# Scores stage of a graph network: the product with the attention vectors as a fourth pipeline stage, and the transposes of h in the second half of another bank

## What was changed

The product s becomes the first work of a fourth stage: it is done one turn later, between hT and qv of the pair behind it. The leak moves to the start of VectorE's next turn, and scale moves ahead of the copies of qv. On ScalarE the two copies of s and the two normalisations are put singly between the other steps. hT goes to the unused second half of `first[l]`; the wait for the copy of s moves from hT to qv.

```diff
-            piped(v, 3, [(1, "statistics"), (2, "qv"), (1, "scale"), (0, "y"), (2, "z")], run, link, ...)
+            piped(v, 4, [(3, "z"), (1, "statistics"), (1, "scale"), (2, "qv"), (0, "y")], run, link, ...)
...
-                if name == "h":
-                    a.wait_ge(S["scale"], k + 1)
-                    a.sem_inc(T["passed_a"], 1)
-                    for l in range(PAIR):
+                for l in range(PAIR):
+                    if name == f"h {l}":
+                        a.wait_ge(S["scale"], k + 1)
+                        a.sem_inc(T["passed_a"], 1)
                         normalise(nc, N, x, h, k, l).then_inc(S["h"], 1)
-                for l in range(PAIR):
                     if name == "hT":
                         a.wait_ge(S["hT"], mark(k, l))
-                        nc.scalar.activation(hT[l][:, :], second[l][:, 1, :], ACT.Copy).then_inc(S["hTk"], 1)
+                        nc.scalar.activation(hT[l][:, :], first[l][:, 1, :], ACT.Copy).then_inc(S["hTk"], 1)
...
-                    if name == "s":
+                    if name == f"s {l}":
...
-            piped(a, 3, [(2, "hT"), (2, "qv"), (1, "root"), (2, "z"), (1, "h"), (2, "s")], run)
+            piped(a, 4, [(2, "hT"), (3, "s 0"), (1, "root"), (3, "s 1"), (1, "h 0"), (2, "qv"), (1, "h 1"), (2, "z")], run)
...
                     if name == "hT":
-                        if not (isinstance(k, int) and k == 0):
-                            p.wait_ge(S["sk"], mark(k - 1, l))
                         p.wait_ge(S["h"], mark(k, l))
                         for b in range(GB):
-                            last = nc.tensor.transpose(second[l][:, 1, b * P:(b + 1) * P], h[l][:, b * P:(b + 1) * P], ident)
+                            last = nc.tensor.transpose(first[l][:, 1, b * P:(b + 1) * P], h[l][:, b * P:(b + 1) * P], ident)
                         last.then_inc(S["hT"], 1)
                     if name == "qv":
                         p.wait_ge(S["hTk"], mark(k, l))
+                        if not (isinstance(k, int) and k == 0):
+                            p.wait_ge(S["sk"], mark(k - 1, l))
...
-            piped(p, 3, [(1, "yT"), (2, "hT"), (2, "qv"), (2, "z"), (2, "s")], run)
+            piped(p, 4, [(1, "yT"), (2, "hT"), (3, "s"), (2, "qv"), (2, "z")], run)
```

More of the change, by code:

```diff
@@ L1234, in run @@
                                                        ALU.mult, ALU.max).then_inc(S["leak"], 1)
-            piped(v, 3, [(1, "statistics"), (2, "qv"), (1, "scale"), (0, "y"), (2, "z")], run, link, PAIR + NORM_STATISTICS + NORM_SCALE + PAIR)
+            piped(v, 4, [(3, "z"), (1, "statistics"), (1, "scale"), (2, "qv"), (0, "y")], run, link, PAIR + NORM_STATISTICS + NORM_SCALE + PAIR)
         @block.scalar
```

## The computation

```python
x = x + L0(h)                                # residual of layer 0 (its batch norm is applied here)
h = jnp.maximum(_layernorm(x), 0.0)
Xq = (h @ W_lin.T).reshape(bt, n, 4, 32)
Xv = (h @ W_val.T).reshape(bt, n, 4, 32)     # used later
e = jnp.einsum('behd,hd->beh', leaky_relu(Xq[:, src] + Xq[:, dst], 0.2), a)
```

## Where the time went without the edit

| what | value |
|---|---|
| median of three runs | 2227.36 us |
| profiled execution's own time; its span | 2230.03 us; 2228.3 us |
| busy over the span: PE, DVE, ACT | 83%, 75%, 54% |
| 920 to 960 us (inside the stage's loop): PE busy, DVE busy, ACT busy, granted clock | 37.22, 28.00, 27.78 us of 40; 1.00 |
| 900 to 1060 us, PE waits at the product s (L1309) for the leak (L1233) | 7.9 us, 11 times (its weight load: 20.1 us, 22 times) |
| 900 to 1060 us, PE waits at the transposes of h (L1291) for the copy of s (L1271) | 2.9 us, 12 times |
| mean of one ScalarE copy of qv: L1260, L1261 | 385 ns, 378 ns |
| mean of one ScalarE copy of s (L1271), of one z copy (L1265) | 998 ns, 1025 ns |

### Its profile

The page is one execution under the profiler, slowest core; times in us unless marked ns, Lnnn a source line. Parts: engine busy times, 40 slices in busy tenths (PEclk is TensorE's granted clock), DMA queues, the critical chain, the costliest instruction groups (busy, mean ns, idle before and its releaser), DMA issues. The chain is left out here.

```text
span 2228.3 us, 35322 instructions
## 1 busy us (share of the span) xinstructions
PE 1840.0 (83%) x9135; PEld 1430.8 (64%) x9135; DVE 1672.2 (75%) x6963; ACT 1210.9 (54%) x2947; POOL 116.9 (5%) x335
## 2 busy tenths in 40 slices
PE   3688898898767764999558999998698999999898
PEld 3566666676523322555346777776488888888888
DVE  5899999999898887777565555564577777777776
ACT  1255555555356652666425555555466666666665
POOL 0001101111000000000020111110000000000000
PEclk7555555555589996999879999999799999999998
DMA  4200000000000000000000000000201101100100
GB/s 115 58 1 0 0 0 0 0 0 0 1 1 1 1 1 1 3 2 2 11 1 29 19 19 19 19 19 29 76 1 38 38 1 39 38 20 20 38 20 20
DMA packets 29401, 38.97 MB, mean 17 GB/s; under 512 B 2749, under 2 KB 21886, under 8 KB 28030
## 3 DMA queue, kind: packets, MB, share of 16 engines
q1 hardware_dynamic: 29310, 37.88, 5.2%
HBM read 20.57 MB, written 17.30 MB: 17 GB/s over the span
## 5 line engine op out<-in xcount | busy, mean ns | idle before, releaser
L1728 ACT ACTIVATE ls_g<-ls_gates,ls_lbias 128x256 f32<-128x256 f32 (+2 forms) x624 | 304.7, 564 | 111.7 <-PE ls_gates L1690 57.4
L1657 PE MATMUL ls_gates<-ls_Xhi,ls_Wih_hi 128*128 128x256 f32 (+2 forms) x624 | 215.5, 357 | 65.1 <-DVE ls_Xhi L1827 45.9
L1657 PE MATMUL ls_gates<-ls_Xhi,ls_Wih_lo 128*128 128x256 f32 (+2 forms) x624 | 212.0, 352 | 0.0
L1657 PEld LDWEIGHTS ls_gates<-ls_Xhi,ls_Wih_hi 128*128 128x128 f32 x624 | 128.3, 206 | 78.8 <-DVE ls_Xhi L1827 50.3
L642 ACT ACTIVATE eig_mu<-eig_pS,tiny 128x1 f32<-128x1 f32 x126 | 33.0, 262 | 243.2 <-PE eig_pS L709 239.1
L1657 PE MATMUL ls_gates<-ls_Xlo,ls_Wih_hi 128*128 128x256 f32 (+2 forms) x624 | 143.2, 348 | 0.2
L1479 ACT ACTIVATE g_lane<-g_B 128x512 f32<-128x512 f32 x128 | 74.5, 594 | 119.4 <-PE g_B L1554 67.1
L716 PE MATMUL eig_pP<-IAQ,eig_u 128*128 128x128 f32 x252 | 94.4, 475 | 48.6 <-DVE eig_u L493 46.9
L1657 PEld LDWEIGHTS ls_gates<-ls_Xhi,ls_Wih_lo 128*128 128x128 f32 x624 | 128.1, 205 | 8.7
L1774 ACT ACTIVATE ls_g<-ls_c 128x512 f32<-128x512 f32 (+2 forms) x144 | 70.4, 489 | 115.3 <-DVEq L1813 115.3
L716 PEld LDWEIGHTS eig_pP<-IAQ,eig_u 128*128 128x128 f32 x252 | 59.2, 292 | 104.7 <-DVE eig_u L493 104.7
(11 more groups left out here) (482 smaller groups left out, 4982.0 us busy)
## 6 DMA issues: line engine op xcount, KB each, us to landing
rest<-x SPq DMA_DIRECT2D x16, 512.0 KB, 2.6
ls_xr<-rest SPq DMA_DIRECT2D x8, 1024.0 KB, 4.8
out<-ls_xr SPq DMA_DIRECT2D x16, 512.0 KB, 3.2
raw_Wih<-in_Wih SPq DMA_DIRECT2D x1, 1024.0 KB, 4.9
raw_Whh<-in_Whh SPq DMA_DIRECT2D x1, 1024.0 KB, 6.9
scratch<-g_lane SPq DMA_DIRECT2D x32, 16.0 KB
g_lane<-scratch SPq DMA_DIRECT2D x1, 512.0 KB, 3.7
L_W<-in_L_W SPq DMA_DIRECT2D x2, 128.0 KB
```

The costliest lines, as they stand in the source:

```text
L1657: return nc.tensor.matmul(G[l][:, q, 0:n].rearrange("p (w b) -> p w b", b=LB), Wx[w][:, w0 + q * P:w0 + (q + 1) * P], view(X(i, l, part), ...
L1728: return nc.scalar.activation(g[l][GATE[q]][:, 0:n], G[l][:, GATE[q], 0:n], ACT.Tanh if q == "g" else ACT.Sigmoid, bias=bias[:, (skip - 1) ...
```

## Expected

The prediction took a ring of dependences through VectorE and ScalarE as the bound, 13.93 us a turn against 13.72: +3 us over 14 turns, about +1 filling, -2 draining, net +1.5 us, so 2229 us, range 2222 to 2235.

## Measured

The kernel with the change takes 2230.01 us (median of 20 runs, 2228.26 to 2231.71), the kernel before 2226.67 us (20 runs, 2225.31 to 2228.49).

What follows compares the result with a forecast made beforehand.

Steps and rivals of the forecast that it cites:

- The limit: Scores stage: a ring of dependences limits the turn, and what the change takes from TensorE becomes its wait for qv copies.
- The size of the ring: Scores stage, from one start of z to the next: links summing to 13.93 us a turn, against 13.72 before.
- The way to slower: Scores stage: hand-overs, or the copy of s before h, add 0.3 us a turn, giving 2233 us; slower had chance 0.28.
- Filling and draining: Ends of the scores stage: filling costs about 1 us more, draining gives back about 2 us, both estimates.
- within 0.2%: Whole kernel's time: the case of staying within 0.2% of the kernel before, given chance 0.50.
- What TensorE could gain: Scores stage: TensorE back to back, without its two stops, would have a turn of about 12.5 us; time 2210 us.

## Looking back

### Why the prediction was right

The main cause, outright: the change takes TensorE's two stops out of the turn, but it also closes a ring of dependences of 13.97 us per turn, from the edge product z through its copy, the leak, the layer norm's statistics, the first normalisation and the qv copies back to z. The turn of before was 13.74 us. TensorE waits for that ring instead, so the stage became 1.9 us longer in the traces and the time 3.3 us longer in the medians. With the qv copies of the first lane moved ahead of the first normalisation, which takes that normalisation out of the ring and changes no engine's work, the turn fell to 12.99 us and the time to 2213.97 us, against 2230.01 us with the change and 2226.67 us before.

- The limit. The prediction held that what TensorE gains is lost again as a wait for the qv copies. The trace after shows that wait 11 times in 160 us, 0.7 us each, where the wait for the leak had stood with the same total (7.9 us). A second new stop, 0.37 us at qv for the copy of s, was not foreseen. It cost nothing: moving the second copy of s ahead of the root removed it and left the turn at 13.97 us and the time at 2230.57 us. That the ring also runs through the leak is read from the trace: the residual addition, which had 2.77 us of idle time in front of it before, now starts as the leak ends. No run took the leak out of the ring.
- The size of the ring. The sum was 13.93 us, from rows of the kernel before. Link by link, forecast and measured: z to the copy of its second lane 3.72 and 3.76; that copy 1.06 and 1.06; the leak 1.15 and 1.14; the statistics 3.88 and 3.87; to the first normalisation 1.82 and 1.90; its four operations 1.54 and 1.55; the qv copies of a lane and the start of z 0.76 and 0.69. Durations carried over, since the operations are unchanged; what had to be found was which of them now follow each other.
- The way to slower. It was that hand-overs, or the copy of s before the normalisation, add 0.3 us to the ring. The ring came out only 0.04 us longer than the sum, and the normalisation still waited 0.59 us for scale when that copy had ended, so the copy wasn't on the ring.
- Filling and draining. Foreseen were +3 us for the turns, +1 for filling and -2 for draining; the two traces have +2.84, +1.09 and -2.03. The last two were rough estimates without rows, and a match to 0.1 us is closer than they could promise. The sum in the stage is +1.90 us.
- The predicted 2229 us lies 1 us below the measured 2230.01, and "within 0.2%" was the likeliest case; the loss of 0.15% is real. Some of that closeness is luck: the forecast was a rise of 1.5 us and the measured rise is 3.3, but the forecast started from the 2227.36 us of three runs, 0.7 above the median of 20. Of the 3.3 us between the medians, 1.4 aren't found in the stage. The rest of the program, the same operations in each kernel, took 1992.8 to 1998.0 us in the six profiled executions (span less stage), so one trace of each can't say where those 1.4 us are. That stays open.
- What TensorE could gain. The prediction gave TensorE alone a turn of about 12.5 us without its two stops. Its steps, start to start where no wait stands between them, add up to 12.38 us in the traces (an estimate), which bears it out. But no run reached it: with the second copy of s ahead of the root as well as the qv copies ahead of the normalisation the turn was 12.72 us, beside a second chain of 12.71 us through ScalarE's queue that the prediction didn't have. And the stop at the transposes of h wasn't to be gained by a free bank: with only the bank changed in the kernel before, TensorE stopped 0.34 us at qv instead, as ScalarE copies s before hT, and the time stayed (1.0003, interval 0.9994 to 1.0013). The forecast of the time didn't rest on either, since it took the first ring for the limit.

The Trainium skill, page "Perfetto Trace Analysis", section "Matmul Optimizations", asks that all eight PSUM banks be used so that more instructions can go side by side. Here the unused bank alone gave nothing (1.0003), because the engine that empties it was the one that came late. The same page of the Trainium skill, section "Optimization Strategy", says of a gap that repeats on the engine that should be saturated that it can mean too little memory for the next tile, in number or size of buffers. The gap of 0.71 us before z repeats in every turn, and it wasn't that: the order of two steps on ScalarE removed it with the same buffers.

### What to carry to other kernels

When a step is moved to a later pipeline stage, follow the dependences once around the loop, from one operation to the same one a turn later, across the engines' in-order lists: a turn is at least as long as the longest such ring, however free each engine looks. A step put first in an engine's list makes all behind it wait for its input; here the leak did that to the statistics and the normalisation to the qv copies. Removing a stop is worth something only if it lies on that ring, and when the ring is cut, the next one must be looked for before the gain is counted.

### What was not expected of the hardware

The granted TensorE clock of the same opening work differs between profiled executions: the first 100 us and the 300 us behind them, first in the kernel before, then with the change (columns: stretch, its length, busy us and instructions of PE, PEld, DVE, ACT and POOL, granted clock, DMA share, GB/s).

```profile
0.00:100.00 100.00, 50.14 (x174) 39.64 (x174) 70.03 (x436) 14.50 (x58) 7.85 (x49) 0.62 0.35 96
100.00:400.00 300.00, 261.18 (x966) 202.65 (x966) 275.03 (x1868) 161.31 (x620) 30.12 (x134) 0.56 0.00 0
```

```profile
0.00:100.00 100.00, 51.03 (x174) 40.44 (x174) 69.72 (x434) 14.26 (x56) 7.85 (x49) 1.00 0.35 96
100.00:400.00 300.00, 266.23 (x966) 207.32 (x966) 274.47 (x1863) 160.84 (x622) 30.11 (x134) 0.68 0.00 0
```

The operations there are the same. The time at which the stage starts doesn't follow that clock: over the six profiled executions it lies between 861.38 and 864.36 us, and the two whose first 100 us had a clock of 1.00 start at 861.67 us (the change) and 864.36 us (the bank alone). But the mean clock of a whole execution (0.827 and 0.861 in these two) goes with the time. Of the 19 runs of the kernel before that stand beside the experiments, the nine with a mean clock of 0.824 to 0.827 have a median of 2225.99 us and the ten with 0.846 to 0.862 one of 2227.99 us; with the change it is 2229.70 us (eleven runs, 0.825 to 0.828) and 2230.84 us (nine runs, 0.847 to 0.862). So the runs with the higher mean clock are the longer ones, by one to two us; why isn't shown. The mean clock is no sign of what a change did, and the loss stands in both groups, with 3.7 and 2.9 us.
